# Permuting and scanning the sorted edges of 84 groups between the message steps instead of in the node loop

## The edit

For the first six sorted batches (84 groups) the edges, slots and flags are loaded between the message steps into a ring of six buffers; the mask, the eight permuting products, the two scans and the product run there, one piece at a time between the parts of a step, and the three results of a group go to a new table in HBM. In the node loop these groups load the results in place of edges, slots and flags. The last 14 groups are done as before. The queue of SyncE now waits for a batch's slots and flags to be stored before it loads them. The two PSUM banks of the sort become one.

```diff
+        u_d = dram("u_d", [WG, P, 3 * 2 * SL])
...
+        PER_BATCH = SB // GT
+        BATCHES_EARLY = NB - 1
+        EARLY_U = BATCHES_EARLY * PER_BATCH
...
+        for k in range(BATCHES_EARLY):
+            first, last = step_of["edge", SORT_END[k] + 1], step_of["edge", SORT_END[k] + 5]
+            for j in range(PER_BATCH):
+                early_of[first + j * (last + 1 - first) // PER_BATCH].append(k * PER_BATCH + j)
...
+                def early_load(g):
+                    b = g % E_RING
+                    if g >= E_RING:
+                        sp.wait_ge(w["pp"], g - E_RING + 1)
+                        sp.wait_ge(w["u"], g - E_RING + 1)
+                    sp.dma_start(e_rows[b][0:SL, :, :], win_rows[:, g * GT:g * GT + GT, :]).then_inc(early_in[b], 16)
+                    sp.dma_start(e_slot[b][0:SL, :], slot_d[g * GT:g * GT + GT, :].rearrange("w s -> (w s)").unsqueeze(0)
+                                 .to_broadcast([SL, GT * SL])).then_inc(early_in[b], 16)
+                    for q in range(4):
+                        two = flag_d[g * HALF + q].rearrange("f h s -> (f h s)")
+                        sp.dma_start(e_flag[b][DE * q:DE * q + DE, :, :].rearrange("p f s -> p (f s)"),
+                                     two.unsqueeze(0).to_broadcast([DE, u_w])).then_inc(early_in[b], 16)
+
+                def early_store(g):
+                    sp.wait_ge(w["u"], g + 1)
+                    sp.dma_start(u_d[g], e_u[g % RING][:, :, :].rearrange("p f s -> p (f s)")).then_inc(u_out[g % RING], 16)
...
+                        if k < BATCHES_EARLY:
+                            sp.wait_ge(order_out[k % 2], 64 * (k // 2 + 1))
...
+                def early_scans(k):
+                    for g in range(k * PER_BATCH, (k + 1) * PER_BATCH + 1):
+                        if g < (k + 1) * PER_BATCH:
+                            early_perm(g)
+                        yield
+                        if g > k * PER_BATCH:
+                            b, f = (g - 1) % RING, (g - 1) % E_RING
+                            dve.wait_ge(w["pp"], g)
...
+                            run = own.note(nc.vector.tensor_tensor_scan(e_u[b][:, 0, :], e_flag[f][:, 0, :], ps[pp_bank_early[b % 2]][:, 0:2 * SL], 0.0,
+                                                                        ALU.mult, ALU.add))
+                            yield
+                            own.note(nc.vector.tensor_tensor_scan(e_u[b][:, 1, :], e_flag[f][:, 1, :], ps[pp_bank_early[b % 2]][:, 0:2 * SL], 0.0,
+                                                                  ALU.min, ALU.max))
+                            yield
+                            dve.wait_ge(own.sem, run)
+                            nc.vector.tensor_tensor(e_u[b][:, 2, :], e_u[b][:, 0, :], e_flag[f][:, 2, :],
+                                                    ALU.mult).then_inc(w["u"], 1)
+                            yield
...
                 for kind, g in tail_steps:
                     step(step_of[kind, g])
+                    for v in early_of[step_of[kind, g]]:
+                        early_permute(v)
...
+                    if g < EARLY_U:
+                        pool.dma_start(f_in[b][:, :, :].rearrange("p f s -> p (f s)"), u_d[g]).then_inc(a_loaded[b], 16)
+                        return
...
                 def hidden(g):
-                    pe.wait_ge(w["u"], g + 1)
+                    if g < EARLY_U:
+                        f = f_in[g % RING]
+                        pe.wait_ge(a_loaded[g % RING], fed(g))
+                        scanned = (f[:, 0, :], f[:, 1, :], f[:, 2, :])
+                    else:
+                        pe.wait_ge(w["u"], g + 1)
+                        scanned = (sums, tops, means)
...
                 for g in range(WG):
                     hidden(g)
-                    if g + 1 < WG:
+                    if EARLY_U <= g + 1 < WG:
                         permute(g + 1)
```

More of the change, by code:

```diff
@@ L650, in graph_layers @@
         r_win, r_dst = ranking("rank_win", "read"), ranking("rank_dst", "done", "h_used", "t_used")
+        RING = 4
+        flat = rows[:, :, :].rearrange("p t c -> p (t c)")
+        w = {n: sem(f"win_{n}") for n in ("bias", "perm", "pp", "u", "z", "hid", "v_ps", "v0", "high",
+                                          "left", "mid", "v", "sel", "pick", "picked", "o_ps", "y")}
+        ch_loaded = [sem(f"win_ch_loaded{b}") for b in range(RING)]
+        a_loaded = [sem(f"win_a_loaded{b}") for b in range(RING)]
+        u_out = [sem(f"u_out{b}") for b in range(RING)]
+        early_in = ch_loaded + [loaded["src"], loaded["edges"]]
+        early_before = [0] * RING + [32, 32]
         hg = {s: sem(f"hist_{s}") for s in ("oh", "used", "rows", "base")}
@@ L669, in graph_layers @@
         SORT_END = [at + 5 for at in SORT_AT]
-        assert EARLY < MG and SORT_END[-1] + 2 < MG
+        assert EARLY < MG and SORT_END[-1] + 2 < MG and SORT_END[-2] + 5 < MG
         def edge_load(eng, tile, source, what):
@@ L675, in edge_load, with early_rows @@
                           source[FT * P:E].rearrange("(p o) -> p o", o=1)).then_inc(loaded[what], 16)
-        k_ps = [ps[6 + b][0:SB, 0:SL] for b in range(2)]
-        z_ps = ps[5][0:SL, 0:SB]
+        k_ps = ps[6][0:SB, 0:SL]
+        z_ps = ps[6][0:SL, P:P + SB]
+        pp_bank_early = (7, 5)
+        E_RING = len(early_in)
+        def early_rows(at, k, c):
+            return flat[:, at:at + k * c].rearrange("p (k c) -> p k c", k=k)
+        PER_BATCH = SB // GT
+        BATCHES_EARLY = NB - 1
+        EARLY_U = BATCHES_EARLY * PER_BATCH
+        ch_before = [16 * 6 * len(range(b, EARLY_U, E_RING)) for b in range(RING)]
+        u_w = 3 * 2 * SL
+        e_width = GT * RE + GT * SL // 2 + u_w
+        e_rows = [early_rows(b * e_width, GT, RE) for b in range(E_RING)]
+        e_slot = [flat[:, b * e_width + GT * RE:b * e_width + GT * RE + GT * SL // 2].bitcast(BF16) for b in range(E_RING)]
+        e_flag = [early_rows(b * e_width + GT * RE + GT * SL // 2, 3, 2 * SL) for b in range(E_RING)]
+        e_u = [early_rows(E_RING * e_width + b * u_w, 3, 2 * SL) for b in range(RING)]
+        e_perm = [flat[0:SL, E_RING * e_width + RING * u_w + b * GT * SL:E_RING * e_width + RING * u_w + (b + 1) * GT * SL]
+                  for b in range(2)]
+        assert E_RING * e_width + RING * u_w + 2 * GT * SL <= NT * RE
+        early_of = {n: [] for n in range(len(steps))}
+        for k in range(BATCHES_EARLY):
+            first, last = step_of["edge", SORT_END[k] + 1], step_of["edge", SORT_END[k] + 5]
+            for j in range(PER_BATCH):
+                early_of[first + j * (last + 1 - first) // PER_BATCH].append(k * PER_BATCH + j)
+        batch_first = [n - 1 for n in early_of if early_of[n] and early_of[n][0] % PER_BATCH == 0]
         hT_of = {"node": ps[2], "edge": ps[0]}
@@ L782, in _ @@
                 for n in range(first_tail, len(steps) + LAG):
+                    if n not in batch_first:
+                        for v in early_of.get(n + 1, ()):
+                            early_load(v)
+                    for v in early_of.get(n - 1, ()):
+                        early_store(v)
+                    if n < len(steps) and steps[n][0] == "edge" and steps[n][1] in SORT_END:
+                        k = SORT_END.index(steps[n][1])
+                        sorted_rows(k)
+                        if k < BATCHES_EARLY:
+                            sp.wait_ge(order_out[k % 2], 64 * (k // 2 + 1))
+                    if n in batch_first:
+                        for v in early_of[n + 1]:
+                            early_load(v)
                     if n >= LAG:
@@ L791, in _ @@
                             take(SORT_AT.index(g - 1) + 1)
-                        if g in SORT_END:
-                            sorted_rows(SORT_END.index(g))
                 for b in range(XR):
@@ L798, in _ @@
                     sp.wait_ge(order_out[b], 64 * len(range(b, NB, 2)))
+                for b in range(RING):
+                    sp.wait_ge(u_out[b], 16 * len(range(b, EARLY_U, RING)))
                 sp.sem_inc(made["messages"], 1)
@@ L1075, in sort_batch @@
                     dve.wait_ge(srt["k_ps"], n + 1)
-                    done = own.note(nc.vector.scalar_tensor_tensor(left[0][:, :], k_ps[b], float(P), iota_n[0:SB, 0:SL],
+                    done = own.note(nc.vector.scalar_tensor_tensor(left[0][:, :], k_ps, float(P), iota_n[0:SB, 0:SL],
                                                                    ALU.mult, ALU.add))
@@ L1123, in sort_batch, with early_perm @@
                                             ALU.add).then_inc(srt["end"], 1)
+                def early_perm(g):
+                    dve.wait_ge(early_in[g % E_RING], early_before[g % E_RING] + 16 * 6 * (g // E_RING + 1))
+                    if g >= 2:
+                        dve.wait_ge(w["pp"], g - 1)
+                    nc.vector.tensor_scalar(e_perm[g % 2], e_slot[g % E_RING][0:SL, :], row_n[0:SL, 0:1], None,
```

(83 more changed lines are left out.)

## The program it belongs to

```python
h = jnp.maximum(_layernorm(x, axis=-1), 0.0)
x = x + (segment_sum(h[src] * edge_weight[:, None], dst) @ W_neigh + b_neigh + h @ W_self.T)
# second layer
seg_sum = segment_sum(edge_attr, src)
seg_max = where(cnt > 0, segment_max(edge_attr, src), 0)
seg_mean = seg_sum / maximum(cnt, 1)
z = concatenate([seg_sum, seg_max, seg_mean, u[batch]], axis=1)
x = x + (relu(z @ W1 + b1) @ W2 + b2)
```

## The kernel as it stood

| what | before |
|---|---|
| time, median of 3 (lowest to highest) | 2048.94 us (2034.68 to 2050.62) |
| time of the profiled execution; its span | 2045.79 us; 2043.7 us |
| busy over the span: VectorE (DVE), GpSimd (POOL), TensorE (PE), ScalarE (ACT) | 71%, 54%, 49%, 33% |
| VectorE, 1500 to 1900 us (node loop) | 384.0 of 400 us busy |
| VectorE, 800 to 1300 us (message steps) | 308.1 of 500 us busy |
| DMA share, 1700 to 1900 us | 0.81, at 204 GB/s |

### Profiler output for the unedited kernel

How to read it: one execution, slowest core, us unless ns; L and a number is a source line. 1 busy time by engine, 2 the same in 40 slices (tenths; PEclk the granted TensorE clock), 3 DMA queues, 4 the chain that set the end, 5 groups by cost and what they waited for, 6 DMA issues and landing times. The chain is left out here.

```text
span 2043.7 us, 39392 instructions
## 1 busy us (share of the span) xinstructions
PE 1004.9 (49%) x13560; PEld 877.0 (43%) x13561; DVE 1451.3 (71%) x3307; ACT 679.0 (33%) x1766; POOL 1109.7 (54%) x1407
## 2 busy tenths in 40 slices
PE   0032454545554454323333224446666787877674
PEld 0021343444443443223322224436666677766564
DVE  2054575667675666446755549869999999999997
ACT  0012465555554554222221113313232223332322
POOL 7656564564555465666767667244444444444440
PEclk9999676676665665555665556669999878899997
DMA  9900232333332333234433324277778778788783
GB/s 275 154 10 11 61 95 69 82 84 82 77 84 66 76 83 81 72 92 110 109 97 103 77 70 118 77 188 201 205 201 206 193 191 207 200 205 202 205 200 79
DMA packets 433692, 255.34 MB, mean 125 GB/s; under 512 B 373693, under 2 KB 381117, under 8 KB 432813
## 3 DMA queue, kind: packets, MB, share of 16 engines
q1 hardware_dynamic: 283198, 144.42, 28.8%
q0 software_dynamic: 46976, 72.79, 13.7%
q10 hardware_dynamic: 103312, 35.54, 6.8%
HBM read 164.15 MB, written 88.42 MB: 124 GB/s over the span
## 5 line engine op out<-in xcount | busy, mean ns | idle before, releaser
L857 POOL DMA_INDIRECT by_win<-rows,idx_win x391 | 388.0, 992 | 331.0 <-DVE idx_win L366 208.2
L851 POOL DMA_INDIRECT xg_all<-in_x_dram,idx_src x391 | 395.3, 1011 | 167.2 <-issue 117.6
L1190 PE MATMUL ps<-ident,h 128*128 128x128 f32 x588 | 145.6, 396 | 454.7 <-ACT hT L1294 233.8
L1190 PEld LDWEIGHTS ps<-ident,h 128*128 128x128 f32 x588 | 99.1, 204 | 478.5 <-issue 395.3
L1408 POOL DMA_DIRECT2D rows<-by_win x98 | 51.0, 520 | 374.5 <-DVE arena L1439 328.1
L1268 ACT ACTIVATE sq<-xc 128x512 f32<-128x512 f32 x147 | 92.5, 629 | 375.0 <-DVE xc L960 208.7
L1413 POOL DMA_DIRECT2D rows<-flag_d x392 | 195.3, 505 | 11.7 <-issue 11.7
L1286 ACT ACTIVATE h<-xc,stat 128x64 f32<-128x64 f32 x784 | 196.2, 333 | 0.0
L1617 ACT ACTIVATE arena<-arena 96x512 bf16<-96x512 f32 x98 | 61.9, 631 | 389.7 <-DVE arena L1475 389.7
L1203 PE MATMUL ps<-wsT,hT 128*128 128x128 f32 x784 | 161.6, 374 | 46.5 <-DVE zeros L1010 26.6
L1577 PE MATMUL ps<-arena 96*128 96x64 bf16 x2352 | 87.5, 195 | 187.2 <-DVE arena L1486 187.2
(11 more groups left out here) (199 smaller groups left out, 2561.6 us busy)
## 6 DMA issues: line engine op xcount, KB each, us to landing
rows<-message SPq DMA_DIRECT2D x784, 36.4 KB, 3.5
rows<-flag_d POOLq DMA_DIRECT2D x392, 72.0 KB, 3.8
rows<-s_d SPq DMA_DIRECT2D x98, 256.0 KB
out_dram<-rows ACTq DMA_DIRECT2D x97, 256.0 KB
message<-m_row SPq DMA_DIRECT2D x48, 388.0 KB
arena<-in_x_dram SPq DMA_DIRECT2D x70, 256.0 KB
s_d<-arena SPq DMA_DIRECT2D x70, 256.0 KB
zeros<-slot_d POOLq DMA_DIRECT2D x98, 144.0 KB, 3.7
```

Of the source, the lines that this page charges most:

```text
L851: nc.gpsimd.indirect_dma_start(out=xg[g % RX][:, t % GT, :], out_offset=None, in_=x, in_offset=bass.IndirectOffsetOnAxis(ap=idx_src[:, t:t ...
L857: nc.gpsimd.indirect_dma_start(out=by_win, out_offset=bass.IndirectOffsetOnAxis(ap=idx_win[0:parts, t:t + 1], axis=0), in_=rows[0:parts, t ...
L1190: last = nc.tensor.transpose(hT_of[kind][:, P * k:P * k + P], h[n % 2][:, 2 * k:2 * k + 2, :].rearrange("p a c -> p (a c)"), ident[:, :])
```

## A guess before measuring

DMA transfers were taken to bound the thirty edge steps (97 us more) and a chain through TensorE the node loop (35 us less). Together 62 us slower, 2110 us, range 2040 to 2185.

## Timing with the edit

Slower: a run takes 8.3% more time than it did.

The kernel became slower. After the change the median is 2219.85 us (2205.49 to 2227.43, ten runs) against 2052.04 us for the kernel before in the same comparison; the ratio is 1.0828 with a 95% interval of 1.0786 to 1.0871. The profiled executions have spans of 2200.7 us and 2043.7 us, 157.0 us apart.

The account below looks back on a forecast made before the run.

Parts of the forecast that it names:

- The direction: Whole kernel: slower by over 1% at chance 0.68; within 1% 0.17; faster by over 1% 0.15.
- 97 us lost in the message steps: Thirty edge steps: DMA engines need 407 us for 107 MB at 262 GB/s, against 310 us estimated before.
- 35 us gained in the node loop: Node loop: 0.42 us of slack per group, times 84 groups, is the whole gain from removing VectorE's work.
- The chain behind VectorE: Node loop: value, ScalarE copy, left, picks, low, edge and hidden products nearly fill the 6.81 us period; slack 0.42 us.
- TensorE's durations taken as fixed: Node loop: hidden products start at 1609.86, last 1.55 us and end at 1611.41, before value at 1611.83.
- Transfers as the price of the message steps: Thirty edge steps: 70 MB added beside 37 MB need 407 us at 262 GB/s, 97 us more.
- VectorE's shortage hidden in the longer steps: Thirty edge steps: 168 us of added work meet about 122 us idle, 46 us too few, hidden in DMA's 97 us.

## Review

### Why the prediction was wrong

The forecast was 62 us slower, as 97 us lost in the message steps less 35 us gained in the node loop; the kernel became 168 us slower, 8.3%. The direction was right. Stretch by stretch, in profiled executions 157 us apart, the message steps lost 115 us and the node loop lost another 51 us where a gain was forecast. That second error is the larger: 86 us, against 18 us in the message steps. Without it the time would have been about 2134 us, 24 us above the forecast.

**The main cause.** The change makes two stages worse. In the thirty edge steps that take in the early groups (320.6 us before, 435.7 us after) the gathers, which had filled most of GpSimd's time (busy for 221 us of 321, and 64 us between its instructions with nothing shown to wait for), now wait for VectorE for 94.7 us instead of 25.6 us, and VectorE waits for loads and for TensorE's products, with the rest of its sequence behind them. In the node loop TensorE lost work, and with it its clock: the mean granted clock of the first 83 periods fell from 0.94 to 0.70, and the loop took 717.3 us instead of 666.7. When eight products that nothing reads were put back into each early group's period, and the results still came from HBM, the clock rose to 0.89, the loop took 665.9 us, and the ratio to the kernel before fell from 1.0828 to 1.0515.

**The chain behind VectorE: right at full clock.** The prediction said that, once the mask, scans and product are gone, the period is set by a chain through value, ScalarE, edge products and hidden products with 0.42 us of slack under the old 6.81 us. The fast periods after the change are 6.44 us, 0.37 us less. Had all 83 periods been so, they would have taken 534.5 us instead of 570.0 (83 x 6.44), which is the forecast gain of 35 us.

**TensorE's durations taken as fixed: the step that failed.** The prediction took the hidden products' 1.55 us from the old loop and put them into the new one, so that the slack became a gain of 35 us. In the slow periods they take 2.80 us and the edge products 1.44 us instead of 0.86, 1.83 us more together. Both lie on the very chain that had just become the longest, so the period grows by 1.80 us, to 8.24 us, and more than half of the periods (46 of 83) were slow. The loop lost 51 us instead.

Before, VectorE's work bounded the period (6.60 of 6.81 us), and TensorE had 4.64 us of work in it, with 2.17 us of idleness ahead of the edge products. The changed loop's fast period has 4.18 us of TensorE work in 6.44 us, with 2.26 us of idleness there, and after two fast periods in a row the clock mostly fell to the lower level.

```profile
1605.02:1611.83 6.81, 4.64 (x110) 4.18 (x107) 6.60 (x12) 2.05 (x3) 3.26 (x6) 1.00 0.78 199
```

```profile
1609.16 0.86 PE L1577 MATMUL ps<-arena 96*128 96x64 bf16 x24 [2.17 <-DVE arena L1486]
```

These differences are small; that the missing work is the cause rests on the run that put work back, and what exactly makes the clock fall is not shown. The Trainium skill, in "TensorE: Matmul & The Clock Gate" (Part 1, the HAM clock gate), states that the clock is granted at 1.2 or 2.4 GHz according to how busy the engine has been; the trace agrees with the two levels, with the same hidden products at 1.55 us in a period of granted clock 1.00 and at 2.80 us in one of 0.50.

**Transfers as the price of the message steps: nearly the right size, mostly the wrong reason.** The prediction divided 107 MB by 262 GB/s and got 407 us for the thirty steps. They took 435.7 us at 230 GB/s and a DMA share of 0.80. By the forecast's own sum, an estimate, that is 288 GB/s for full engines and 348 us for the 100 MB that moved: the rate of the engines was not the limit. With nearly all of the added transfers left out, at 85 GB/s, the steps still took 399.9 us: transfers account for 36 us by themselves. That the number came near was luck; other limits stand close behind. With VectorE freed from waiting for TensorE, and all transfers and VectorE work kept, the steps took 401.6 us, 34 us less. Transfers and VectorE's added work taken away together gave 382.5 us; its waits taken away too, 372.7 us, no clear step; seven of eight products as well, 350.6 us. The Trainium skill says in "Trainium Kernel Development and Optimization" (Key Constraints) that transfers issued from different engines run on the same 16 DMA engines; the trace agrees in so far as the added transfers on SyncE's queue raised the share of the same engines from 0.36 to 0.80.

**VectorE's shortage hidden in the longer steps: not contradicted.** VectorE's added 168 us were said to be 46 us too many, hidden in the longer steps. When that work was cut by 108 us and all else kept, the steps took 437.7 us in the trace, no less than with the full work: waits for loads and products grew by as much as the work shrank. By the medians up to some 24 us may have been gained, not clear of noise.

**What the estimate did not contain.** It added up resources and no waits. Before, VectorE had four steps of lag between a step's start and the use of its projections, and a stall of TensorE did not reach it at once. The early scans need products that TensorE issues behind the same step's transposes and projections. VectorE then stands still at the scan, the step behind it is not centred, and the gathers wait for their buffer (94.7 us instead of 25.6 us). This chain is argued from the order of the instructions. That the coupling costs is shown by the run without VectorE's waits (and without TensorE's wait for earlier scans), where the gathers waited 31.5 us and the steps were 34 us shorter. How it costs is not settled: with one product of eight and the waits kept, VectorE's waits at the first scan fell from 51.5 to 14.3 us too, yet the gathers still waited 75.1 us for VectorE and the steps were only 11 us shorter.

**What stays open.** 30 us of the steps' growth are left when transfers, VectorE's wide work, its waits and seven of eight products are all gone, against a spread of about 11 us. VectorE is still busy for 244 us there instead of 213 us, with 336 short instructions. The sort's single PSUM bank and the queue's wait for the sorted order were not tried. In the node loop 18 of 83 periods stayed slow with the extra products.

### What to carry to other kernels

Before work is moved out of a loop, look for the chain that will be the longest next, and ask whether it runs through TensorE: if TensorE is left with less to do per period, take its durations at the lower clock as well as the upper one. Work moved into "idle" time of another stage is not priced by busy shares alone; work put into an engine's sequence that has to wait for another engine's answer within the step holds up what stands behind it (here the gathers' wait for VectorE went from 25.6 to 94.7 us). When several limits lie close together, taking away one shows its share only up to the next, so test them also in combination.

### What the runs showed of the hardware

Eight products per group that nothing reads, 0.56 us of TensorE's time, sped the node loop up by 51.4 us (717.3 to 665.9 us), as the granted clock rose from 0.70 to 0.89. Even so, about one period in five was still slow, while the loop of the kernel before kept a mean granted clock of 0.94, with as much TensorE work per period (4.64 us, and 4.66 us in a fast period with the extra products) in a longer period: 6.81 us instead of 6.44 us.

While gathers were being issued, TensorE's products came in small portions, 0.7 us or 1.4 us apart, with no releaser in the profile. In the kernel before, TensorE's idle times without a releaser reached 33.6 us at a time in the thirty steps; whether they are of the same kind is not shown. What holds the instructions back is not shown by any run here. The Trainium skill describes in "Runtime: NRT & Kernel Launch" (Instruction fetch mechanics) that an engine refills its instructions through a DMA queue of its own; whether that is the reason here was not tested.
